# Hidden sums of the dense experts in three fp16 passes, routed work one group later, and a rearranged end of the expert block

**Trace summary.** How to read it: one execution, slowest core, us unless ns; L and a number is a source line. 1 busy time by engine, 2 the same in 40 slices (tenths; PEclk the granted TensorE clock), 3 DMA queues, 4 the chain that set the end, 5 groups by cost and what they waited for, 6 DMA issues and landing times.

```text
span 1229.8 us, 31299 instructions
## 1 busy us (share of the span) xinstructions
PE 1159.1 (94%) x11867; PEld 760.7 (62%) x11874; DVE 811.9 (66%) x2028; ACT 680.4 (55%) x1374; POOL 819.9 (67%) x1095
## 2 busy tenths in 40 slices
PE   4899899889678999999999999999999999999997
PEld 2355566568454666766666766676666666566665
DVE  3778778513276787677678668668757866866552
ACT  2534342336124566666656666666665666666665
POOL 0778200311325488798797888879879778888896
PEclk9999999989898999999999999999999999999998
DMA  8200110012104402132030130222203104022001
GB/s 322 112 1 1 39 40 1 22 56 85 28 1 90 113 20 45 30 68 45 19 78 16 32 84 14 45 48 50 45 19 79 30 17 87 11 45 63 18 2 35
DMA packets 74753, 60.10 MB, mean 49 GB/s; under 512 B 38950, under 2 KB 69162, under 8 KB 73516
## 3 DMA queue, kind: packets, MB, share of 16 engines
q1 hardware_dynamic: 73580, 56.02, 18.5%
q0 software_dynamic: 1024, 2.09, 0.6%
HBM read 19.70 MB, written 4.72 MB: 20 GB/s over the span
## 4 chain that ended last, share of the span: by engine, by line
PE 66%; ACT 2%; DVE 1%; issue 1%; DVEq 0%
PE S L1892 10%; PE S L1893 9%; PE S L1894 9%; PE A L1882 9%; PE O L1906 5%; PE O L1907 5%; PE O L1904 5%; PE M L1873 2%; PE M L1850 2%; PE M L1851 2%; PE M L1852 2%; PE M L1867 1%; PE M L1860 1%; PE M L1858 1%; PE M L1859 1%
## 5 line engine op out<-in xcount | busy, mean ns | idle before, releaser
L1634 POOL TENSOR_TENSOR plow<-prob 128x512 f16<-128x512 f32 (+3 forms) x640 | 589.0, 931 | 94.3 <-ACT prob L2108 70.5
L2108 ACT ACTIVATE prob<-S,keep_sigma 128x512 f32<-128x512 f32 (+3 forms) x640 | 396.1, 626 | 264.5 <-PE S L1894 261.5
L2209 DVE CUSTOM_DVE_ANT_0 junk<-A,mask_rows,part 128x512 bf16<-128x512 f32 (+3 forms) x384 | 249.0, 648 | 98.5 <-PE A L1882 77.3
L1904 PE MATMUL O<-V,prob 128*128 128x65 f16 x2176 | 232.7, 193 | 0.2 <-POOL plow L1634 0.2
L1906 PE MATMUL O<-V,prob 128*128 128x64 f16 x2176 | 232.5, 194 | 0.0
L1907 PE MATMUL O<-V,plow 128*128 128x65 f16 x2176 | 231.6, 192 | 0.0
L1892 PE MATMUL S<-rows 97*128 97x512 f16 (+3 forms) x640 | 223.1, 349 | 3.8 <-ACT prob L2108 3.5
L1893 PE MATMUL S<-rows 96*128 96x512 f16 (+3 forms) x640 | 222.3, 347 | 0.0
L1882 PE MATMUL A<-rows 96*128 96x512 f16 (+3 forms) x640 | 221.0, 346 | 1.3 <-DVE part L2209 1.0
L1894 PE MATMUL S<-rows 96*128 96x512 f16 (+3 forms) x640 | 220.7, 345 | 0.0
L1904 PEld LDWEIGHTS O<-V,prob 128*128 128x128 bf16 x2176 | 203.0, 97 | 23.5 <-POOL plow L1634 0.3
(11 more groups left out here) (366 smaller groups left out, 1864.3 us busy)
## 6 DMA issues: line engine op xcount, KB each, us to landing
rows<-stage_rows SPq DMA_DIRECT2D x64, 256.0 KB, 3.4
V<-stage_v SPq DMA_DIRECT2D x16, 516.0 KB, 4.7
W<-in_W SPq DMA_DIRECT2D x2, 2048.0 KB
shifted<-turned SPq DMA_DIRECT2D x32, 128.0 KB, 2.3
rows<-stage_pos SPq DMA_DIRECT2D x64, 64.0 KB, 3.2
w<-in_w SPq DMA_DIRECT2D x2, 1024.0 KB
xe_rows<-zero SPq DMA_DIRECT2D x1, 1280.0 KB, 6.0
ye_rows<-xe SPq DMA_DIRECT2D x5, 256.0 KB, 3.2
```

The source lines that it names most:

```text
L1634: pool.tensor_tensor(plow[:, k % PB, 0:w], full, full.bitcast(BF16).rearrange("p (q e) -> p q e", e=2)[:, :, 1], ALU.subtract).then_inc(s_ ...
L1904: pe.matmul(both, high[:, cs, 1], vh[h][:, j, 0:HS + 1], start=(j == 0 and s == 0), stop=False, skip_group_check=True)
L2108: act.activation(prob[:, k % PB, 0:w], S[k % 2][:, 0:w], ACT.Exp, scale=sigma[:, 2 * p + h:2 * p + h + 1]).then_inc(s_exp, 1)
L2209: dve.tensor_tensor_reduce(junk[:, g % 2, 0:w], A[g % 2][:, 0:w], add, -1.0, before, ALU.add, ALU.min, out).then_inc(s_max, 1)
```

**Old kernel.**

| what | value |
|---|---|
| median of 3 runs | 1230.09 us (1226.89 to 1234.21) |
| profiled execution | 1231.76 us, its span 1229.8 us |
| TensorE busy over the span | 1159.1 us (94%) |
| VectorE, ScalarE, GpSimd busy | 811.9, 680.4, 819.9 us |
| hidden sums (L978), whole kernel | 67.5 us busy, 128 instructions (two for each sum) |
| 16 indirect sends end, routed experts start | 252.7 us, 270.5 us |
| routed experts end, gathers back run | 296.8 us, 302.6 to 323.1 us |
| VectorE in the last part: scales; add of a group; `x1` of a chunk and its statistics | 3.6 us; 1.1 us; 1.4 and 1.3 us |
| expert block's last instruction, first of the attention block | 366.5 us, 368.9 us |

**Reference program.**

```python
h = (x - mu) / jnp.sqrt(var + 1e-05) * ln_g + ln_b
gw = jax.nn.softmax(jnp.einsum('btd,ed->bte', h, w_moe_gate), axis=-1)
hid = jax.nn.silu(jnp.einsum('btd,efd->btef', h, w1) + b1)      # 4 experts, 512 hidden
eo = jnp.einsum('btef,edf->bted', hid, w2) + b2
ffn = jnp.einsum('bte,bted->btd', gw, eo)
return x + ffn
...
g = _silu(_L0_ffn_ref(xn, L0_ffn_Wg, L0_ffn_W1, L0_ffn_b1, L0_ffn_W2, L0_ffn_b2))   # 16 routed experts, top 1
```

**Modification.**

`w1` and the normalised tokens `h` are each split into a high and a low fp16 half. Each hidden sum is then three fp16 matmuls instead of one in float32. Both are first scaled by bounds: a reduction of `w1` and a matmul over the partitions at the end of the mixer, a copy of `w1` on ScalarE, and a scaling and a subtraction on GpSimd. `h` is split by GpSimd, chunk by chunk. The bias of the gates becomes a matmul over all 128 rows, padded with zeros. The routed experts and the weight work move from group 10 and after to group 11 and after. `x1` of the chunks, the normalised tokens of the first two chunks (which were made at the start of the attention block), and the scaling of `wo` and the halves of `wv` on GpSimd stand in another order.

```diff
-        ROUTED_AT = 10
+        ROUTED_AT = 11
...
-                        pe.wait_ge(s_hT, c + 1)
-                    pe.matmul(H[k % 2][:], w1[:, e * HB + hb, :], hT[:, span(c)], start=True, stop=True).then_inc(s_h, 1)
+                        pe.wait_ge(s_hl, 2 * c + 2)
+                    m = e * HB + hb
+                    pe.matmul(H[k % 2][:], w1_parts[:, 1, m, :], h_parts[:, 0, span(c)], start=True, stop=False)
+                    pe.matmul(H[k % 2][:], w1_parts[:, 0, m, :], h_parts[:, 0, span(c)], start=False, stop=False)
+                    pe.matmul(H[k % 2][:], w1_parts[:, 0, m, :], h_parts[:, 1, span(c)], start=False, stop=True).then_inc(s_h, 1)
...
         @block.gpsimd
         def _(pool):
-            pool.wait_ge(s_hT, 2)
-            pool.memset(zero[:], 0.0).then_inc(s_zero, 1)
+            for c in range(NC):
+                pool.wait_ge(s_hT, c + 1)
+                pool.tensor_copy(h_parts[:, 0, span(c)], hT[:, span(c)]).then_inc(s_hl, 1)
+                pool.wait_ge(s_hl, 2 * c + 1)
+                pool.tensor_tensor(h_parts[:, 1, span(c)], hT[:, span(c)], h_parts[:, 0, span(c)], ALU.subtract).then_inc(s_hl, 1)
+                if c == 0:
+                    pool.memset(gwT, 0.0)
+                    pool.memset(zero[:], 0.0).then_inc(s_zero, 1)
...
+            pool.memset(wo[:, 0, :], 0.0)
+            pool.wait_ge(s_nout, 1)
+            pool.tensor_tensor(wo[:, 1:, :], wo[:, 1:, :], ncol[:].unsqueeze(2).to_broadcast([P, PAIRS, D]),
+                               ALU.mult).then_inc(s_w0l, 1)
+            pool.wait_ge(s_rn, 1)
+            pool.tensor_copy(pair_w[:, 3, 0, :], wv[:, first]).then_inc(s_w0h, 1)
+            pool.wait_ge(s_w0h, 1)
+            pool.tensor_tensor(pair_w[:, 3, 1, :], wv[:, first], pair_w[:, 3, 0, :], ALU.subtract).then_inc(s_w0l, 1)
             pool.wait_ge(s_by, 1)
...
# end of the mixer: TensorE, ScalarE, GpSimd, VectorE
+            def bounds_summed():
+                pe.wait_ge(s_rd, 1)
+                pe.matmul(BOUND, keep["ones"][:], parts[:, 0:2], start=True, stop=True).then_inc(s_rl, 1)
...
+                elif u == UNITS - 1:
+                    bounds_summed()
...
+                elif u == UNITS + 1:
+                    act.wait_ge(s_ln, 2)
+                    act.activation(w1_high, w1_all, ACT.Copy, scale=scales[:, 0:1]).then_inc(s_sqrt, 1)
...
+            pool.wait_ge(s_sqrt, 2)
+            pool.tensor_scalar(w1_all, w1_all, scales[:, 0:1], None, ALU.mult).then_inc(s_scaled, 1)
+            pool.wait_ge(s_scaled, 1)
+            pool.tensor_tensor(w1_low, w1_all, w1_high, ALU.subtract)
...
+            def bound_parts():
+                dve.wait_ge(s_later, LATER_LOADS)
+                dve.tensor_reduce(parts[:, 0:1], w1_all, AX_X, ALU.max, apply_absolute_value=True)
+                step(dve.tensor_scalar(tops[:, 0:1], t0["ln_g"][:], X_NORM, None, ALU.mult))
...
+                if u == UNITS - 2:
+                    bound_parts()
...
# expert block, VectorE
+            def early_tiles1():
+                dve.wait_ge(s_h, len(GROUPS) * HB)
+                for i in range(2 * TPC):
+                    ins = dve.tensor_scalar(early_xn[:, i, :], x_tok[:, i, :], mv1[:, i, 0:1], rstd1[:, i:i + 1],
+                                            ALU.subtract, ALU.mult)
+                step(ins)
...
                 elif n == ROUTED_AT + 3:
                     column_tops(4, 1)
                     bias_tops(6, 1)
+                    for c in range(2):
+                        x1(c)
+                        statistics1(c)
                 elif n == ROUTED_AT + 4:
                     column_tops(8, 2)
...
-                    x1(2)
-                    statistics1(2)
                     early_norms1()
                     scales()
+                    dve.wait_ge(s_mu, 16)
+                    dve.tensor_scalar(keep["mu"][:, 1, :], keep["mu"][:, 0, :], -1.0, 1.0, ALU.mult, ALU.add)
+                    early_tiles1()
                 if n != ROUTED_AT:
                     add(n)
                 if n == ROUTED_AT + 3:
-                    for c in range(2):
-                        x1(c)
-                        statistics1(c)
+                    x1(2)
+                    statistics1(2)
+                    early_variance1()
             x1(NC - 1)
...
# attention block, VectorE
-            normal(0)
-            normal(1)
             dve.memset(xT[:, 0:1], 0.0).then_inc(s_pad, 1)
```

More of the change, by code:

```diff
@@ L35 @@
 X_NORM = 1.001 * D ** 0.5
+H_UNIT = 2.0 ** -11
 MH, MD = 16, 8
@@ L218, in mixer0 @@
         s_x, s_w, s_v = [sem(f"x_loaded{c}") for c in range(NC)], sem("w0_loaded"), sem("dve_step0")
-        s_later = sem("later_loaded")
+        s_later, s_scaled = sem("later_loaded"), sem("w1_scaled")
         s_ln, s_sqrt, s_norm = sem("ln_var0"), sem("ln_sqrt0"), sem("ln_ready0")
@@ L237, in mixer0 @@
         L = DEN[:, 2 * TPC * MH:2 * TPC * MH + NT * RE]
+        BOUND = DEN[:, 2 * TPC * MH + NT * RE:2 * TPC * MH + NT * RE + 2]
+        parts, tops, scales = t0["parts"], t0["tops"], t0["scales"]
+        w1_all = t0["w1"][:].rearrange("p n d -> p (n d)")
+        w1_high, w1_low = keep["xT"][:, 0:T].bitcast(F16)[:, 0:T], keep["xT"][:, 0:T].bitcast(F16)[:, T:2 * T]
         order = [("T", c) for c in range(NC)]
@@ L392, in sums @@
                     if c == NC - 1:
-                        pe.wait_ge(s_rd, 2)
+                        pe.wait_ge(s_rd, 4)
                     for i in range(TPC):
@@ L403, in route_logits @@
                 for i in range(NT):
-                    ins = pe.matmul(L[:, i * RE:(i + 1) * RE], xnT[:, 2 + i * P:2 + (i + 1) * P], wg[:], start=True, stop=True)
-                ins.then_inc(s_rl, 1)
+                    pe.matmul(L[:, i * RE:(i + 1) * RE], xnT[:, 2 + i * P:2 + (i + 1) * P], wg[:], start=True, stop=True)
+            def bounds_summed():
+                pe.wait_ge(s_rd, 1)
+                pe.matmul(BOUND, keep["ones"][:], parts[:, 0:2], start=True, stop=True).then_inc(s_rl, 1)
             for c in range(NC):
@@ L506, in beat @@
                 if u == UNITS:
-                    act.wait_ge(s_rd, 1)
+                    act.wait_ge(s_rd, 3)
                     act.activation(rexp, rdiff, ACT.Exp).then_inc(s_re, 1)
+                elif u == UNITS + 1:
+                    act.wait_ge(s_ln, 2)
+                    act.activation(w1_high, w1_all, ACT.Copy, scale=scales[:, 0:1]).then_inc(s_sqrt, 1)
                 elif u == UNITS + 5:
-                    act.wait_ge(s_ln, 2)
+                    act.wait_ge(s_ln, 3)
                     act.activation(std[:, 0:EARLY], vare[:, 0:EARLY], ACT.Sqrt).then_inc(s_sqrt, 1)
@@ L557, in _ @@
             at_beats(beat)
+            pool.wait_ge(s_sqrt, 2)
+            pool.tensor_scalar(w1_all, w1_all, scales[:, 0:1], None, ALU.mult).then_inc(s_scaled, 1)
+            pool.wait_ge(s_scaled, 1)
+            pool.tensor_tensor(w1_low, w1_all, w1_high, ALU.subtract)
+            for k, v in ((2, t0["ln_g"]), (3, t0["ln_b"])):
+                pool.tensor_scalar(scales[:, k:k + 1], v[:], scales[:, 1:2], None, ALU.mult)
+            pool.tensor_tensor(scales[:, 4:5], tops[:, 0:1], tops[:, 1:2], ALU.mult)
         @block.vector
@@ L654, in bc @@
                 return t.unsqueeze(2).to_broadcast([P, NT, n])
+            def bound_parts():
+                dve.wait_ge(s_later, LATER_LOADS)
+                dve.tensor_reduce(parts[:, 0:1], w1_all, AX_X, ALU.max, apply_absolute_value=True)
+                step(dve.tensor_scalar(tops[:, 0:1], t0["ln_g"][:], X_NORM, None, ALU.mult))
+                dve.scalar_tensor_tensor(tops[:, 0:1], t0["ln_g"][:], -X_NORM, tops[:, 0:1], ALU.mult, ALU.max)
+                step(dve.scalar_tensor_tensor(tops[:, 1:2], t0["ln_b"][:], -1.0, t0["ln_b"][:], ALU.mult, ALU.max))
+                step(dve.tensor_tensor(parts[:, 1:2], tops[:, 0:1], tops[:, 1:2], ALU.add))
+                dve.tensor_scalar(parts[:, 0:2], parts[:, 0:2], H_UNIT, None, ALU.mult).then_inc(s_rd, 1)
             def route_top():
@@ L660, in route_top @@
                 dve.wait_ge(s_later, LATER_LOADS)
+                dve.tensor_scalar(tops[:, 0:2], BOUND, 1e-30, None, ALU.max).then_inc(s_rd, 1)
                 step(dve.tensor_reduce(rmax, logits, AX_X, ALU.max))
@@ L663, in route_top @@
                 dve.tensor_tensor(cand, logits, bc(rmax, RE), ALU.is_ge).then_inc(s_rd, 1)
-                dve.wait_ge(s_rd, 2)
+                dve.reciprocal(scales[:, 0:2], tops[:, 0:2]).then_inc(s_ln, 1)
+                dve.wait_ge(s_rd, 4)
                 step(dve.tensor_tensor(cand, cand, rank_order[:].unsqueeze(1).to_broadcast([P, NT, RE]), ALU.mult))
@@ L700, in early_tiles @@
                 first = slice(0, EARLY)
-                dve.wait_ge(s_sqrt, 2)
+                dve.wait_ge(s_sqrt, 3)
                 step(dve.reciprocal(rstd[:, first], std[:, first]))
@@ L758, in experts0 @@
         vare, std, newt = (sb(n + "0b", [P, NT]) for n in ("vare", "std", "newt"))
```

(75 more changed lines are left out.)

**Effect.** The kernel now needs 0.75% more time.

The changed kernel takes 1240.33 us (median of 11 runs, 1236.91 to 1244.62) against 1231.72 us for the kernel before in the same runs (1226.89 to 1234.32). The ratio is 1.0075, with a 95% interval of 1.0056 to 1.0095: slower by about 9 us. The profiled execution of the changed kernel took 1236.6 us with a span of 1234.9 us. It is faster than each of the eleven, so the trace shows 5.1 of the roughly 9 us.

A forecast was written before the change was run, and what follows sets the result against it. TensorE was taken to bound the expert block until all route rows are counted, and VectorE its end. 8 us there plus 1 in attention minus 2.5 in the mixer saves about 6.5: 1223.5 us, range 1216 to 1230.

The forecast's parts named there:

- the sum: Whole kernel: expert block ends 8 us earlier, attention gains 1, mixer's end costs 2.5; about 6.5 us saved.
- fit where it idles: GpSimd: the halves of `h` and `w1` fit into its idle time, with no cost entered.
- The strongest opposite case: Mixer's chain stalls 5 us or more, the longer VectorE tail hides TensorE's saving, and the time stays at 1231 us.
- the bounds: Mixer's end: reduction of 2048 columns, five small steps, a matmul waiting for them and a ScalarE copy cost 2 to 3 us.
- One group ahead of the routed experts: Expert block: one more dense group, 3.2 + 3.73 us, stands before the routed experts and is gone from the end.
- The 8 us that I forecast for the block's end: Expert block's end: VectorE sets it, and with its work in the new order it comes about 8 us earlier.
- the 3.5 to 4 us by which the routed experts were to start earlier: Expert block: sends start 9.5 us earlier, one more group stands ahead, so routed experts start 3.5 to 4 us earlier.
- The 1 us more that I expected from transposing at once: Attention block's start: it transposes at once, not behind the tokens where TensorE idled 6.62 us; 1 us more saved.
- The gain while routes are counted: Expert block before the slots: eight stages save 1.2 us each by fp16 hidden sums, 9.5 us off the path.

**Why the prediction was wrong.**

I forecast 1223.5 us, 6.5 us less; the kernel takes 1240.3, 9 us more. The likely direction was wrong. By the runs the 9 us are a loss of 9 (two GpSimd instructions that hold up VectorE), a loss of 6 to 7 (one dense group put ahead of the routed experts) and a gain of some 7 by the rest. The first was in no term of the sum.

**The main cause was waved through.** I wrote that the scaling and the low half of `w1` on GpSimd "fit where it idles", and put them at nothing. GpSimd does idle at the mixer's end, but its two instructions of 2048 columns (5.47 and 4.07 us) hold up VectorE: casts of 128x16, 0.17 us each before, take 4.88 and 3.92 us and end with GpSimd's instructions. The mixer's last chain, the attention output and its projection, queues behind them. TensorE idles 9.41 us and then, over the next 8 us, works at a granted clock of 0.74 on average, between its levels of 1.2 and 2.4 GHz (0.50 and 1.00). With these two instructions replaced by one of 2.35 us on VectorE the kernel takes 1230.4 us, ratio 1.0003 instead of 1.0075; the two instructions alone, put into the kernel before, make it 1.0072. That is 9 us. The Trainium skill, "SBUF — State Buffer", section "SBUF: two separate sides", says that VectorE and GpSimd share one pair of ports as an exclusive lock for a whole instruction, where the VectorE instruction runs in a two-port mode or has two inputs in SBUF. The ends of the casts, within 0.05 us of GpSimd's, agree; so does the run with the two instructions in 16 pieces each, where the casts took 0.19 us. Not every small instruction waits: a reciprocal of 128x16 that VectorE began 0.33 us into GpSimd's took its 0.25 us, as before. So an idle GpSimd is not free to use: what its long instructions hold up on VectorE decides.

**The strongest opposite case named the right place but the wrong mechanism.** It had the mixer's chain stalled by the bounds (reduction, five small steps, matmul, copy on ScalarE), for which the sum took 2 to 3 us. They cost 1.4 us: with all of them in place and only GpSimd's two instructions gone, the mixer's last projection starts at 138.2 us, and at 136.8 before.

**One group ahead of the routed experts was priced, but what it gives back was overrated.** I took 6.9 us ahead (it is 6.6) and counted on it being gone at the end. But TensorE does not set the end: in the changed kernel it is through at 362.4 us and VectorE at 373.4. A dense group behind the routed experts is nearly free there; ahead of them it costs nearly all of its time, though the tokens were long loaded (the load was issued at 261.2 us and landed some 6.3 us later, the tokens were used at 282.9). Taking the group back behind the routed experts in the changed kernel gives back 0.55% (1232.3 us); putting it ahead of them in the kernel before, with nothing else, costs 0.46% (1237.8 us).

**What ends the expert block was read wrong, and the new order helped all the same.** I wrote that VectorE sets the end of the block in the kernel before. VectorE is through there at 366.5 us, but the attention block starts at 368.9, 3.1 us behind GpSimd's scaling of `wo`; in two more profiled executions of kernels with the old order the attention also starts 3.1 us behind it. Beside that scaling VectorE's last addition takes 2.27 us instead of the usual 0.69, so a sign that the two engines hold each other up stood in the trace before. The change moved the scaling ahead. From the first column-sum matmul in the third group behind the routed experts to the start of the attention block it was 31.1 us before, is 25.7 now, and 26.9 with the group put back behind. So the order is worth some 4.2 us by the traces (no run has it alone). The 8 us that I forecast for the block's end, less the 3.5 to 4 us by which the routed experts were to start earlier, had left 4 to 4.5 for it: the size was right, by a path that I had not seen. The 1 us more that I expected from transposing at once is not to be seen: from its start to the end of the span the attention block takes 860.9 us before and 861.0 now.

**The gain while routes are counted was sized at 9.5 us and is 4.7.** TensorE loses 7.5 us of busy time in that stretch, but its idle time grows by 2.8 us; 2.6 us of that are longer waits for VectorE's counting and for Silu. VectorE, which counts the route rows, is busy 63.6 of 75 us there. I had its load from a window that ran nearly 8 us past the last count, where it has almost nothing to do. Silu also grew from 687 to 777 ns, because its scale now comes from a tensor. The Trainium skill, "ScalarE: Activation LUTs", section "What ACT_TABLE_LOAD costs", puts each such operand at about 93 ns, and 90 ns are seen here; I had left the instruction at 0.69 us.

**The start of the expert block grew by 1.1 us**, from 9.5 to 10.6 us between its first matmul and its first hidden sum. GpSimd's cast of `h` and its clearing of the gates' rows run beside VectorE's normalisation of eight tiles, which took 4.91 instead of 1.96 us. That the one causes the other is likely and not shown, as no run separates them.

What was right: three fp16 matmuls do take 0.65 us instead of 0.95, and the rest of the change is a gain. With the two GpSimd instructions replaced by the one on VectorE and the group put back, the kernel takes 1224.3 us against 1231.9 before, ratio 0.9944 (0.9925 to 0.9963). That this is close to my forecast is luck: it is another kernel, and its gain is made of other terms.

**What to carry to other kernels.**

Before work goes to an idle GpSimd, read what VectorE does in the same microseconds: a small cast on VectorE can wait for the whole of a long GpSimd instruction (4.88 us for 0.17 here), and everything queued behind it waits too. Shorter pieces shorten that wait, but the pieces cost more in sum (16 us instead of 9.5 here), so the work must also end before the next barrier. And independent work is worth most beside a stretch that another engine bounds: a matmul group of 6.6 us moved from such an end to ahead of a chain cost 6 to 7 us here.

**What was not expected of the hardware.**

TensorE's clock can fall while the profile calls TensorE busy all the time. In three of the eight profiled executions (the kernel before with the two GpSimd instructions added, the kernel before with the routed experts one group later, and the changed kernel with both costs taken out) the mixer lost some 4 us at 124 to 132 us, with the same instructions up to there as in others that did not. The next rows are windows of the kernel before with the routed experts one group later: the busy us of TensorE's matmuls and weight loads, VectorE, ScalarE and GpSimd, then TensorE's granted clock, the DMA share and GB/s.

```profile
122.00:124.00 2.00, 2.00 (x20) 2.00 (x19) 2.00 (x4) 0.35 (x3) 2.00 (x2) 1.00 0.00 0
124.00:126.00 2.00, 2.00 (x15) 2.00 (x14) 1.00 (x1) 0.27 (x2) 1.38 (x2) 0.68 0.03 8
126.00:128.00 2.00, 2.00 (x4) 0.97 (x4) 0.00 (x0) 0.00 (x0) 0.00 (x0) 0.50 0.00 0
```

The granted clock falls from 2.4 to 1.2 GHz (1.00 to 0.50) during 32 float32 matmuls of only 16 columns each, and two matmuls of 512 columns then take 2.05 us instead of 1.10:

```profile
121.98 4.34 PE L404 MATMUL denom<-wg,xnT 128*128 128x16 f32 x32
126.16 2.05 PE L388 MATMUL numer<-z,sel 128*128 128x512 f32 x2
```

In the profiled execution of the kernel before, the same 32 matmuls ran at 1.00 throughout. What decides between the two is not shown. The difference is about half as large as the spread of either kernel's runs (7.4 and 7.7 us; how much of that it makes is not shown), and it shifts every later time of such a trace: milestones of single executions have to be compared with it in mind.
